# Four changes of order in a four-layer transformer kernel

## What was changed

Four edits. In layer 1's top-k loop the scores of tile i + 1 are made and copied in step i (two tiles in step 0). A's stream of layer 1 gets an empty first step placed ahead of all else in its body, in which GpSimd makes the masked keys. The second prologue runs within the second body, behind batch 1's H, which is moved ahead of batch 0's Y; x of batch 0 gets a semaphore of its own, layer 0's modulation stands behind the first norm, and the weights of layers 1 and 3 are loaded ahead of the rest of layer 0's. In the last cross-attention the scores of four groups of heads are issued next to each other, then the four terms that subtract the maxima.

```diff
 def a_uses(l, b):
     if l == 1:
+        yield []
         yield from ([("P", ("wm", 2 * t + p)) for p in range(2)] for t in range(TT))
...
+def scores_at(i):
+    return [j for j in ((0, 1) if i == 0 else (i + 1,)) if j < G * TT]
...
     if which == "A":
-        return spread(n, 0.05, 0.86)
+        return [-0.01] + spread(n - 1, 0.05, 0.86) if lb[0] == 1 else spread(n, 0.05, 0.86)
...
+    if lb == SEQ[1]:
+        return spread(n, -0.2, 0.0)
     return spread(n - 1, 0.45, 0.85) + [0.9]
...
     for i, body in enumerate(bodies()):
-        if i == 2:
-            second_prologue()
         at = {s: streams[s](*lb) for s, lb in body.items()}
-        for s in order_of(body):
+        order = order_of(body)
+        for n, s in enumerate(order):
+            if i == 1 and order[n - 1:n + 1] == ["H", "Y"]:
+                second_prologue()
             next(at[s])
...
+                def scores_of_four_groups(l, b, r):
+                    at = [take("R", l, b, "cs", r, p) for p in range(2)]
+                    for g in range(G):
+                        pe.matmul(at[g // 2][0:LC, g % 2 * N:(g % 2 + 1) * N],
+                                  kblk[group(g), r * LC:(r + 1) * LC], qT[group(g), :], start=True, stop=False)
+                    for g in range(G):
+                        mm = pe.matmul(at[g // 2][0:LC, g % 2 * N:(g % 2 + 1) * N],
+                                       neghot[group(g), r * P:r * P + LC], mT4[group(g), :],
+                                       start=False, stop=True)
+                        if g % 2 == 1:
+                            mm.then_inc(*filled("R", l, b, "cs", r, g // 2))
...
-                        if i < G * TT:
-                            g, t = divmod(i, TT)
-                            key = ("R", l, b, "ts", i)
+                        for j in scores_at(i):
+                            g, t = divmod(j, TT)
+                            key = ("R", l, b, "ts", j)
                             pe.matmul(take(*key)[:, 0:HG * LC], qT[:, t * P:(t + 1) * P],
...
-            for l in (0, 1, 3):
+            for l in (1, 3, 0):
...
-                        if i < G * TT:
-                            if i >= 3:
-                                act.wait_ge(picked.sem, picked.value(l, b, i - 2))
-                                act.wait_ge(centred.sem, centred.value(l, b, i - 2))
-                            copy(srow[:, (i % 3) * HG * LC:(i % 3 + 1) * HG * LC], ("R", l, b, "ts", i),
+                        for j in scores_at(i):
+                            if j >= 3:
+                                act.wait_ge(picked.sem, picked.value(l, b, j - 2))
+                                act.wait_ge(centred.sem, centred.value(l, b, j - 2))
+                            copy(srow[:, (j % 3) * HG * LC:(j % 3 + 1) * HG * LC], ("R", l, b, "ts", j),
                                  slice(0, HG * LC))
...
-            dve.wait_ge(loaded_first, 16 * N_FIRST)
-            norms(0, bank_of("first"), is_full("first"), is_read("first"))
...
+                else:
+                    dve.wait_ge(loaded_x, 16)
...
+                if (l, b) == (0, 0):
+                    dve.wait_ge(loaded_first, 16 * N_FIRST)
+                    norms(0, bank_of("first"), is_full("first"), is_read("first"))
...
+                if (l, b) == SEQ[1]:
+                    dve.wait_ge(parts_out.sem, parts_out.value(*SEQ[0], 6))
```

More of the change, by code:

```diff
@@ L140, in r_uses @@
         for i in range(G * TT + TAIL + 1):
-            fills = [("S", ("ts", i))] if i < G * TT else []
+            fills = [("S", ("ts", j)) for j in scores_at(i)]
             if 0 <= i - LAG < G * TT:
@@ L452, in build @@
         mod_read = sem("mod_read")
+        loaded_x = sem("loaded_x")
         loaded_first = sem("loaded_first")
@@ L486, in _ @@
         def _(sp):
-            for dst, src in ((x[:, 0:N], a["x"][:, 0:N]), (condT[:, :], a["condT"]), (ident[:, :], a["ident"]),
-                             (cols[:, :], a["cols"])):
+            sp.dma_start(x[:, 0:N], a["x"][:, 0:N]).then_inc(loaded_x, 16)
+            for dst, src in ((condT[:, :], a["condT"]), (ident[:, :], a["ident"]), (cols[:, :], a["cols"])):
                 sp.dma_start(dst, src).then_inc(loaded_first, 16)
@@ L595, in _ @@
             modulation(0, take("first")).then_inc(*filled("first"))
-            pe.wait_ge(vstep.sem, 1)
-            pe.matmul(ring_of["O"][0][:, :], cmx[:, :], x[:, 0:N], start=True, stop=True)
             def second_prologue():
+                pe.wait_ge(vstep.sem, 1)
+                pe.matmul(ring_of["O"][0][:, :], cmx[:, :], x[:, 0:N], start=True, stop=True)
                 for i, l in enumerate((1, 3)):
@@ L603, in second_prologue @@
                 pe.wait_ge(loaded, 16 * N_LOADS)
-                pe.wait_ge(loaded_w[0], 16)
                 pe.wait_ge(vstep.sem, CTX_NORM)
@@ L706, in window_attention @@
                 vs = values_of(l, b)
+                yield
                 pe.wait_ge(*is_read("Y", l, b, "v"))
@@ L863, in cross_attention @@
                         if r < HG:
-                            for p in range(2):
+                            if (l, b) == SEQ[-1]:
+                                scores_of_four_groups(l, b, r)
+                            for p in range(2 if (l, b) != SEQ[-1] else 0):
                                 key = ("R", l, b, "cs", r, p)
@@ L914, in topk_attention @@
                         yield
+                if (l, b) == (0, 0):
+                    pe.wait_ge(loaded_w[0], 16)
                 pe.wait_ge(batch_set.sem, batch_set.value(l, b, 1))
@@ L995, in window_attention @@
             def window_attention(l, b):
-                for _ in range(TT):
+                for _ in range(1 + TT):
                     yield
@@ L1135, in second_prologue @@
                 pool.tensor_tensor(rstd[0:LC, :], veps[0:LC, :], neghalf[0:LC, :], ALU.pow).then_inc(ctx_rstd, 1)
-                for l in (0, 1, 3):
+                for l in (1, 3):
                     pool.wait_ge(loaded_w[l], 16)
@@ L1224, in weights_of_the_end @@
                     add_bias(l, b, 1, xbias)
+                if (l, b) == (0, 0):
+                    pool.wait_ge(loaded_w[0], 16)
                 pool.wait_ge(*is_read("R", l, b, "gate"))
@@ L1741 @@
 MLP_ACT = [ACT.Gelu_apprx_tanh, ACT.Silu, ACT.Gelu, ACT.Gelu_apprx_tanh]
-N_FIRST = 5
+N_FIRST = 4
 N_LOADS = 9
```

## The program it belongs to

```python
# layer 1, self-attention in windows of 64, tokens rolled by 32
scores = einsum('bnqhd,bnkhd->bnhqk', q, k) / sqrt(D); attn = softmax(scores)
# layer 1, cross-attention
scores = einsum('bqhd,bkhd->bhqk', q, k) / sqrt(D)
top_s, top_i = top_k(scores, 16); attn = softmax(top_s)
o = einsum('bhqk,bhqkd->bqhd', attn, take_along_axis(v, top_i))
# layers 0, 2, 3: plain softmax attention to x and to the context, then gelu MLP
```

## The kernel as it stood

| | |
|---|---|
| time, median of 3 runs (lowest to highest) | 2001.59 us (1999.44 to 2007.0) |
| profiled execution: its time, its span | 2001.97 us, 1999.8 us |
| busy TensorE, VectorE | 1580.8 us (79%), 1209.2 us (60%) |
| busy ScalarE, GpSimd | 803.4 us (40%), 301.1 us (15%) |
| chain that ended last, by engine | PE 56%, DVE 23%, ACT 9%, issue 8% |

### One profiled run, no edit

How to read it: one execution, slowest core, us unless ns; L and a number is a source line. 1 busy time by engine, 2 the same in 40 slices (tenths; PEclk the granted TensorE clock), 3 DMA queues, 4 the chain that set the end, 5 groups by cost and what they waited for, 6 DMA issues and landing times.

```text
span 1999.8 us, 26883 instructions
## 1 busy us (share of the span) xinstructions
PE 1580.8 (79%) x9716; PEld 676.6 (34%) x9750; DVE 1209.2 (60%) x4073; ACT 803.4 (40%) x994; POOL 301.1 (15%) x373
## 2 busy tenths in 40 slices
PE   2887889786766666667877888888889898988876
PEld 1222233324344443333432333333233333324243
DVE  3977766415156577686878775757667565653041
ACT  0044446561314234033264364545444354555512
POOL 1001110102021312210211211121212012102020
PEclk8578989897978688677787798999989898999977
DMA  5101010000000000100100201010100102000000
GB/s 200 32 18 50 17 34 1 3 1 1 9 1 26 1 1 17 32 1 1 50 0 1 79 1 50 1 50 1 50 1 12 38 1 50 1 8 6 1 6 6
DMA packets 23370, 42.99 MB, mean 21 GB/s; under 512 B 5883, under 2 KB 16187, under 8 KB 22856
## 3 DMA queue, kind: packets, MB, share of 16 engines
q1 hardware_dynamic: 22664, 36.17, 6.6%
q10 hardware_dynamic: 576, 5.11, 0.6%
HBM read 30.18 MB, written 11.08 MB: 21 GB/s over the span
## 4 chain that ended last, share of the span: by engine, by line
PE 56%; DVE 23%; ACT 9%; issue 8%; POOL 1%; DMA 1%; SPq 1%; ACTq 0%; DVEq 0%; POOLq 0%
PE ps L796 7%; DVE mx L1501 6%; PE ps L814 4%; PE ps L778 4%; PE ps L692 4%; PE ps L869 3%; PE ps L961 3%; PE ps L882 3%; PE ps L950 3%; ACT ptc L1092 3%; PE ps L783 3%; PE ps L873 3%; PE ps L846 2%; PE ps L629 2%; DVE ps L1498 2%
## 5 line engine op out<-in xcount | busy, mean ns | idle before, releaser
L1034 ACT ACTIVATE pt<-ps 128x1024 f32<-128x1024 f32 x384 | 388.8, 1022 | 468.1 <-PE ps L778 277.3
L1501 DVE TENSOR_REDUCE mx<-ps 128x1 f32<-128x512 f32 x512 | 323.0, 684 | 88.3 <-PE ps L692 87.3
L692 PE MATMUL ps<-kstack,qstack 48*128 48x512 bf16 x768 | 223.9, 444 | 67.0 <-DVE mx L1501 29.0
L796 PE MATMUL ps<-pt,vs 128*16 128x512 f32 x1536 | 218.8, 644 | 0.4 <-ACT pt L1034 0.4
L1498 DVE CUSTOM_DVE_ANT_0 ps<-ps,smask 128x512 f32<-128x512 f32 x256 | 171.4, 715 | 69.8 <-PE ps L692 69.6
L778 PE MATMUL ps<-qstack,kstack 51*128 51x512 bf16 x768 | 170.1, 417 | 28.7 <-ACT gact L1113 7.4
L692 PEld LDWEIGHTS ps<-kstack,qstack 48*128 48x128 bf16 x768 | 50.1, 95 | 285.6 <-issue 130.9
L1567 DVE RECIPROCAL mrden<-ps 128x16 f32<-128x16 f32 x64 | 16.3, 255 | 192.2 <-PE ps L814 191.7
L1523 DVE TENSOR_REDUCE cmx<-ps 128x8 f32<-128x616 f32 x96 | 76.2, 797 | 71.5 <-PE ps L846 36.0
L1092 ACT ACTIVATE ptc<-ps,kbias 77x1024 f32<-77x1024 f32 x64 | 67.8, 1105 | 84.2 <-PE ps L882 74.4
L869 PE MATMUL ps<-qT,kwide 32*77 32x512 f32 x384 | 85.6, 661 | 12.1 <-ACT ptc L1092 11.3
(11 more groups left out here) (221 smaller groups left out, 2567.3 us busy)
## 6 DMA issues: line engine op xcount, KB each, us to landing
qk_parts<-split SPq DMA_DIRECT2D x72, 128.0 KB, 2.4
qstack<-qk_parts SPq DMA_DIRECT2D x48, 96.0 KB
kstack<-qk_parts SPq DMA_DIRECT2D x48, 96.0 KB
qstack<-qk_parts SPq DMA_DIRECT2D x48, 64.0 KB
kstack<-qk_parts SPq DMA_DIRECT2D x48, 64.0 KB
w<-in_w ACTq DMA_DIRECT2D x1, 1856.0 KB, 11.7
w<-in_w ACTq DMA_DIRECT2D x1, 1728.0 KB, 17.3
qstack<-qk_parts SPq DMA_DIRECT2D x48, 32.0 KB
```

Source lines behind the costliest of these rows:

```text
L692: pe.matmul(take(*key)[:, :], qstack[r:r + STACK_Q, j * N + t * P:j * N + (t + 1) * P], kstack[r:r + STACK_Q, j * N:(j + 1) * N], start=Tr ...
L796: mm = pe.matmul(ob[o_r:o_r + VS, :], vs[:, (kt * H + hh) * VS:(kt * H + hh + 1) * VS], pt[:, o_p:o_p + N], start=kt == 0, stop=kt == TT - 1)
L1034: act.activation(pt[:, o_p:o_p + 2 * N], bank_of(*key)[:, :], ACT.Exp, scale=SCALE)\
L1501: dve.tensor_reduce(m1, bank[:, :], AX_X, ALU.max).then_inc(*emptied(*key))
```

## Measured

The edit saved 3.8% of the run time.

The changed kernel took 1925.59 us (median of 4 runs, 1923.34 to 1926.21) against 2001.11 us before (median of 4): ratio 0.9615, 95% interval 0.960 to 0.9629, or some 76 us less. Forecast were 38 us.

The account below looks back on a forecast made before the run. Nothing was taken as saturated: engines run fixed-order queues, so a late operand stops everything behind it. 2001.6 - 20 (keys) - 10 (setup) - 8 (scores) - 4 (rounds) = 1959.6 us; with new waits 1964 us, range 1942 to 1985.

Parts of the forecast that it names:

- top-k scores made one step ahead: Layer 1's top-k loop: of VectorE's 56.9 us wait for copied scores, 8 us counted as gain, some moving to other waits.
- Window keys: Four bodies' window scores: masked keys made first remove 20 of the 26 us that TensorE stands waiting.
- Setup: Kernel start: second prologue moved into TensorE's 15.42 us wait for the stacks; net gain 10 us.
- Rounds of four: Last cross-attention: four groups side by side instead of two save about 1 us in each of four rounds, 4 us.
- One of its terms: Setup at the start: the first norm, at 20.98 us, needs only its own x and can run some 4 us earlier.
- The way to the slower side: Top-k steps: ScalarE's earlier copy waits for VectorE's pick, 0.9 us in 64 steps, ending near 2017 us; slower by over 0.5%: 0.06.
- The allowance for new waits: Whole kernel: some gain comes back as new waits, so the forecast is 1964 us instead of the summed 1959.6 us.

## Review

### Why the prediction was wrong in its size

**The main cause of the outcome** is the top-k scores made one step ahead: alone they take the kernel from 2002.3 to 1962.18 us, 40.1 of the some 76 us. The prediction saw the right wait, 56.9 us in which VectorE stands until ScalarE has copied the scores, but counted 8 us of it, on the ground that some would move to other waits. That is the step that failed: the ground was right in kind, but the discount took 49 us and nothing in the trace gave that size. With the scores alone 44.1 us of the wait went (41.8 us in the whole change), and in the six bodies around layer 1 VectorE's whole idle time fell by 36.2 us, from 263.4 to 227.2 us, so only some 8 us moved. How such a wait arises is seen in the timeline of the kernel before:

```profile
740.78 2.09 PE L729 MATMUL ps<-mTw,neghot 32*128 32x512 f32 x8 [0.77 <-ACT ptc L1069]
...
742.61 1.66 PE L733 MATMUL ps<-smask,qstack 32*128 32x128 f32 x32
...
744.20 1.04 PE L738 MATMUL ps<-winbias,identb 128*128 128x512 bf16 x4
...
745.07 0.68 PE L892 MATMUL ps<-kwide,qT 128*128 128x308 f32 x2
...
746.67 0.43 ACT L993 ACTIVATE late<-ps 128x308 f32<-128x308 f32 x1
...
747.13 0.66 DVE L1615 MAX8 top<-late 128x8 f32<-128x77 f32 x4 [2.60 <-ACT late L993]
```

The scores (L892) need q and the keys, which an earlier tile's scores had already read at 723.21 us, and a free PSUM bank. They stand in TensorE's queue behind 4.3 us of window scores (740.78 to 745.07), and VectorE, done with the tile before, idles 2.60 us. In the kernel after, at the same place, the block is as long, and the maxima of the next tile run inside it:

```profile
695.01 1.56 PE L739 MATMUL ps<-mTw,neghot 32*128 32x512 f32 x8 [1.49 <-ACT ptc L1095]
...
696.28 2.00 PE L743 MATMUL ps<-smask,qstack 32*128 32x128 f32 x32
...
697.98 0.64 DVE L1648 MAX8 top<-late 128x8 f32<-128x77 f32 x4
...
698.22 1.41 PE L748 MATMUL ps<-winbias,identb 128*128 128x512 bf16 x4
...
699.47 0.68 PE L916 MATMUL ps<-kwide,qT 128*128 128x308 f32 x2
```

The Trainium skill, TensorE: Matmul & The Clock Gate, Part 3, The mechanism, says that matmuls start and end strictly in program order. The trace agrees: L892 began at 745.07 us, behind the whole block, though q and the keys were there.

With the next scores put only at the end of a step, ahead of the other streams' work, 37.3 us were won: jumping that work is what counts.

**Window keys: right.** Forecast were 20 of the 26.1 us that TensorE stood before the window scores, by making the masked keys first in the body; the keys alone gave 19.7 us and the stall went. The operand was named rightly: before, GpSimd's multiply that masks the keys ended at 690.55 us, and the first window score followed 0.10 us later, as in the other three bodies.

```profile
690.65 1.16 PE L715 MATMUL ps<-qstack,smask 32*64 32x256 f32 x16 [7.93 <-issue]
```

That not all of the 26.1 us came off fits a wait that grew: TensorE stood 27.2 us for normalized tokens (`yz`) with the keys alone, 23.2 us before.

**Setup: right in sum, slightly low.** Forecast were 10 us net from moving the second prologue into the wait for the first stacks, with the wait for the maxima's trip through memory named as the price; the trace gives 11.2 us ahead of the six bodies around layer 1 and shows that wait, 3.54 us. Timed, setup and rounds together were worth 11 to 12.5 us; the setup alone was not timed. One of its terms was off: the first norm started 11.2 us earlier and not 4 us.

**Rounds of four: wrong.** Forecast were 4 us, 1 us in each of four rounds of the last cross-attention, from four groups of heads side by side, a size that no row of the trace showed; the last stage, from its first weight product to the end, went from 94.9 to 94.7 us. The matmuls take no less time side by side: in the first round, which waits for no bank, scores and their subtraction span 3.72 us before (1943.14 to 1946.86 us) and 3.71 us after (1867.62 to 1871.33 us). In a later round four groups need both double banks empty and start after both exponentials of the round before (2.29 us idle instead of 1.18 us); from the end of the second exponential to the weighted output it is 3.48 us, against 3.43 us before. From the first round's exponentials to the last's, 20.74 us became 20.31 us.

**The way to the slower side** did not come. Feared was that ScalarE's earlier copy would wait for VectorE's pick, 0.9 us in each of 64 steps or 57.6 us. It does wait there, 25.0 us in 14 places, less than half of that. With the copy at the end of a step this wait is not in the trace and the kernel is no faster (1964.99 us), so it cost nothing that the times show.

The allowance for new waits, 4.4 us on top of the discounts (1964 - 1959.6 us), was not needed either. In sum: keys 20 as forecast, scores 40 instead of 8, setup 11 to 12 instead of 10, rounds about 0 instead of 4; the rest, some 4 us, is the keys and scores together above their sum and lies within the intervals.

### What to carry to other kernels

When an engine waits for an operand, look at what stands ahead of the producer in its own queue: if the producer's inputs were ready, issuing it earlier can bring most of the wait. Here 40.1 us came of a wait of 56.9 us, and 19.7 of 26.1 us; a discount as deep as from 56.9 to 8 us should name the waits that take the rest. The Trainium skill, Perfetto Trace Analysis, Roofline, says that a kernel whose matmul and memory use are both low is bound by latency, that is by stalls and dependencies. Around layer 1 the trace agrees in part: the DMA share was 0.06, but TensorE was busy 569.21 of 781.4 us, which is not low, and still 64.4 us came off with the same work in another order. Before merging two rounds of work into one, count the buffers that must be free at its start.

### What the runs showed that was not expected

TensorE's busy time around layer 1 fell from 569.21 to 545.49 us with the same 3,877 instructions, while the granted clock of that stretch, a mean over its two levels of 1.2 and 2.4 GHz, rose from 0.79 to 0.83. With the scores alone it was 551.11 us at 0.81, with the keys alone 569.82 us at 0.80. So the quicker matmuls came with the scores, and not with the keys, though the keys took as much idle time from TensorE in that stretch (20.8 us, the scores 19.6 us). How much of the 64.4 us they gave, and not the removed wait itself, the runs don't separate.

Single profiles move by some microseconds where the program did not change: the mark of layer 0's last batch lay at 457.46 us before, at 453.45 us with the scores alone and at 460.85 us with the scores at the end of a step, though up to there all three run the same program. By the next body the first two are at 554.91 and 555.39 us. Positions in one profile are good to about 4 us here, and gains of that size need timed rounds.
